# Lists of chosen rows for groups of 4, 4, 8 and 16 experts instead of four groups of 8

**Profiler page.** The page is one execution under the profiler, slowest core; times in us unless marked ns, Lnnn a source line. Parts: engine busy times, 40 slices in busy tenths (PEclk is TensorE's granted clock), DMA queues, the critical chain, the costliest instruction groups (busy, mean ns, idle before and its releaser), DMA issues.

```text
span 767.6 us, 17452 instructions
## 1 busy us (share of the span) xinstructions
PE 672.7 (88%) x5247; PEld 528.0 (69%) x5247; DVE 526.5 (69%) x1548; ACT 405.5 (53%) x1569; POOL 322.6 (42%) x339
## 2 busy tenths in 40 slices
PE   8799999999999999999888212699999999999992
PEld 4466666666666566666655101399999999999992
DVE  6764786767867678675899888776665676445441
ACT  2367777877778777787683565022222222222220
POOL 3443462444624446244112000436566565665633
PEclk9999999999999999999999655799999999999996
DMA  5600020200202002010001601159898999889921
GB/s 167 221 31 25 26 61 14 73 27 25 63 10 72 26 25 70 3 48 1 26 26 49 223 1 23 35 165 260 250 275 235 267 263 269 261 243 262 278 30 15
DMA packets 57723, 85.28 MB, mean 111 GB/s; under 512 B 11442, under 2 KB 28464, under 8 KB 57648
## 3 DMA queue, kind: packets, MB, share of 16 engines
q1 hardware_dynamic: 47456, 73.77, 29.4%
q0 software_dynamic: 9216, 9.76, 8.1%
q10 hardware_dynamic: 976, 0.89, 0.5%
HBM read 71.70 MB, written 12.69 MB: 110 GB/s over the span
## 4 chain that ended last, share of the span: by engine, by line
PE 54%; ACT 18%; DVE 16%; issue 7%; DMA 2%; POOL 1%; ACTq 1%; DVEq 0%; POOLq 0%
PE pair L991 19%; PE bank L1001 10%; ACT arena L1298 8%; DVE arena L1470 5%; PE pair L1623 5%; PE bank L1586 3%; PE pair L1632 2%; PE bank L1651 2%; ACT arena L561 2%; PE pair L1618 2%; ACT arena L1246 2%; PE bank L1013 2%; ACT arena L1286 1%; PE bank L1565 1%; DMA rows_out<-arena,slot_row 1%
## 5 line engine op out<-in xcount | busy, mean ns | idle before, releaser
L1298 ACT ACTIVATE arena<-pair,arena 112x112 f32<-112x112 f32 x512 | 175.5, 365 | 63.1 <-DVE arena L1470 58.3
L991 PE MATMUL pair<-arena,we 128*128 128x140 f32 x1024 | 138.2, 283 | 0.6 <-ACT arena L901 0.6
L881 POOL DMA_INDIRECT rows_out<-arena,slot_row x64 | 94.4, 1475 | 95.7 <-DVE arena L932 69.1
L991 PEld LDWEIGHTS pair<-arena,we 128*128 128x128 f32 x1024 | 128.5, 190 | 0.9 <-issue 0.9
L909 ACT ACTIVATE arena<-pair 128x140 f32<-128x140 f32 x160 | 45.8, 287 | 150.1 <-PE pair L991 98.1
L944 DVE SCALAR_TENSOR_TENSOR arena<-arena,pair 128x140 f32<-128x140 f32 x160 | 47.7, 298 | 94.7 <-ACT arena L909 49.0
L1298 ACT ACTIVATION_READ_ACCUMULATOR arena<-pair,arena 112x1 f32 x512 | 109.8, 215 | 0.0
L870 POOL DMA_INDIRECT arena<-rows,slot_row x64 | 62.7, 979 | 86.8 <-issue 86.8
L1001 PE MATMUL bank<-arena,we 128*128 128x140 f32 x512 | 83.4, 286 | 0.0
L1470 DVE TENSOR_REDUCE arena<-pair 112x8 f32<-112x896 f32 x64 | 68.9, 1077 | 18.3 <-PE pair L1623 17.6
L1632 PEld LDWEIGHTS pair<-tab,arena 112*112 112x112 f32 x512 | 51.6, 133 | 30.7 <-issue 28.7
(11 more groups left out here) (209 smaller groups left out, 1197.3 us busy)
## 6 DMA issues: line engine op xcount, KB each, us to landing
we<-w_experts_in SPq DMA_DIRECT2D x192, 256.0 KB
wa<-w_adapters_in SPq DMA_DIRECT2D x16, 384.0 KB
arena<-ctx_in SPq DMA_DIRECT2D x8, 448.0 KB, 4.5
arena<-x_in SPq DMA_DIRECT2D x8, 448.0 KB, 3.8
rows_out<-arena SPq DMA_DIRECT2D x8, 448.0 KB, 3.3
rows<-arena SPq DMA_DIRECT2D x8, 448.0 KB, 3.3
arena<-rows,slot_row POOLq DMA_INDIRECT x64
rows_out<-arena,slot_row POOLq DMA_INDIRECT x64
```

The costliest lines, as they stand in the source:

```text
L881: nc.gpsimd.indirect_dma_start(d["out"], bass.IndirectOffsetOnAxis(ap=slot_row[:, h, e:e + 1], axis=0), yr[e % 2][:, h, :], None, compute_ ...
L991: last = nc.tensor.matmul(banks[m % 4][:, part * CAP:(part + 1) * CAP], w[:, col0:col0 + 128], xet[j % 2][:, c, :], start=(c == 0), stop=( ...
L1298: last = nc.scalar.activation(pr[s % 2][:, j, :], banks[BS[s % 4]][0:T, j * T:(j + 1) * T], ACT.Exp, bias=nmx[s // 2 % 2][:, s % 2, j:j + ...
```

**Timings so far.**

| | us |
|---|---|
| median of three runs | 772.27 (768.41 to 773.79) |
| the profiled execution, its own time | 769.41 |
| its span | 767.6 |
| TensorE busy in the span | 672.7 |
| VectorE busy in the span | 526.5 |
| GpSimd busy in the span | 322.6 |
| TensorE busy from 500 to 700 us (200 us) | 199.4 |
| TensorE's wait ahead of the first matmul that places list rows, at expert 4 (L1026) | 0.6 |
| mean time of the two scans of 224 columns (L817 and L819) | 0.68 and 0.66 |

**Reference program.**

```python
    # x: 32 x 112 x 256
    x = x + tanh(g_xattn[0]) * attention(layernorm(x), ctx, ctx, ...)
    xf = layernorm(x).reshape(-1, 256)                       # T = 3584 rows
    h = gelu(concat([xf, stats(xf)]) @ r1_w.T + r1_b)
    probs = softmax(h @ r2_w.T)                              # T x 32
    topp, topi = top_k(probs, 2)
    score = where(routed, probs, -inf)                       # routed: in topi
    idx = argsort(-score, axis=0)[:cap].T                    # 32 x 140
    xe = xf[idx]
    gate, upv = split(einsum('eci,eji->ecj', xe, w_up), 2)   # 32 x 140 x 512
    ye = einsum('ecj,eoj->eco', silu(gate) * upv, w_down)
    out = zeros.at[idx].add(w * ye)
    # and an adapter of 128 for each pair of experts, on the same rows
    x = x + tanh(g_ffn[0]) * (out + adapters)
```

**Change tried.** The groups of experts for which a list is made have 4, 4, 8 and 16 experts, so that a partition of their lists covers 112, 112, 224 and 448 tokens. The later lists' parts are spread over other steps of the experts, five searches of the second list are made before the first expert, and the matmuls that place rows, and the writing of their result, stand within an expert and not between two. GpSimd fetches the first halves of experts 0 to 2, then their second halves, then both halves of expert 3; from then on it fetches expert e + 3 after adding expert e back, where it fetched e + 4. The diff, cut to its core:

```diff
-GE = 8
-LAST_ROUNDS = (11, 12)
-LISTS = NE // GE
-LCH = 128 // GE
-LB = NB // LCH
-LT = LB * T
-LIST_BANKS = (3, 6, 7, 7)
-
-
-LIST_STEPS = {1: [(e, k) for e in range(4) for k in (2, 3, 4, 4, 4)]}
-BASES_AT, PLACED_AT = {}, {4: 1}
-for _g in range(2, LISTS):
-    _e = 8 * _g - 12
-    LIST_STEPS[_g] = [(_e, 2)] + [(_e + 1, k) for k in (2, 3, 4)] + [(e, k) for e in range(_e + 2, _e + 8) for k in (2, 3, 4, 4)]
-    BASES_AT[_e + 1], PLACED_AT[_e + 8] = _g, _g
-LISTED = max(PLACED_AT)
-RANKS = 4
-LIST_AT = [(at, g, n + (RANKS if g == 1 else 0)) for g, steps in LIST_STEPS.items() for n, at in enumerate(steps)]
-assert all(len(steps) + (RANKS if g == 1 else 0) > RANKS + FINDS for g, steps in LIST_STEPS.items()) and LISTED % 4 == 0
+GROUP_OF = (4, 4, 8, 16)
+LISTS = len(GROUP_OF)
+FIRST_OF = [sum(GROUP_OF[:g]) for g in range(LISTS + 1)]
+assert FIRST_OF[LISTS] == NE
+LCH = [128 // n for n in GROUP_OF]
+LT = [NB // n * T for n in LCH]
+LIST_BANKS = (3, 6, 7, 2)
+
+LAST_ROUNDS = {11: (0,), 12: (1,), 13: (2, 3)}
+RANKS, FOUND_AHEAD = 4, 5
+LIST_PARTS = RANKS + FINDS + 1
+
+
+LIST_STEPS = {
+    1: [(e, k) for e in (0, 1) for k in (2, 2, 3, 3, 4, 4, 4)],
+    2: [(1, 4), (2, 4), (2, 4), (3, 2), (3, 3)] + [(3, 4)] * 4 + [(e, k) for e in (4, 5) for k in (2, 3, 3, 4, 4, 4, 4)],
+    3: [(6, 4), (7, 4), (8, 4), (8, 4)] + [(e, k) for e in range(9, 13) for k in (2, 3, 4, 4, 4)]}
+BASES_IN, PLACED_IN = {2: 2, 7: 3}, {2: 1, 6: 2, 14: 3}
+LISTED = 16
+STARTED = {1: RANKS + FOUND_AHEAD, 2: 0, 3: 0}
+LIST_AT = [(at, g, STARTED[g] + n) for g, steps in LIST_STEPS.items() for n, at in enumerate(steps)]
+assert all(STARTED[g] + len(steps) >= LIST_PARTS for g, steps in LIST_STEPS.items())
...
-        act.wait_ge(s_regrouped, 2)
+        act.wait_ge(s_regrouped, len(LAST_ROUNDS))
         for g in range(1, LISTS):
-            nc.scalar.copy(kept[:, g - 1, :], list_bank(g)).then_inc(s_second, 1)
+            nc.scalar.copy(kept[g], list_bank(g)).then_inc(s_second, 1)
...
-                n = LISTS // len(LAST_ROUNDS)
-                first = n * LAST_ROUNDS.index(r)
-                for g in range(first, first + n):
-                    for h in range(LCH // NCH):
-                        last = nc.tensor.matmul(list_bank(g), ways[:, WAY["regroup"] + g * PARTS_OF + h, :], live[DIGITS - 1][:, h * LT:(h + 1) * LT],
-                                                start=(h == 0), stop=((h + 1) * NCH == LCH))
+                for g in LAST_ROUNDS[r]:
+                    for h in range(PARTS_OF[g]):
+                        last = nc.tensor.matmul(list_bank(g), ways[:, WAY["regroup"][g] + h, :],
+                                                live[DIGITS - 1][:, h * LT[g]:(h + 1) * LT[g]],
+                                                start=(h == 0), stop=(h == PARTS_OF[g] - 1))
                 last.then_inc(s_regrouped, 1)
...
+            place_rows(0, h, banks[5 + h][0:HC, 0:GROUP_OF[0]])
 
     def list_bank(g):
-        start = LT * sum(bank == LIST_BANKS[g] for bank in LIST_BANKS[:g])
-        return banks[LIST_BANKS[g]][:, start:start + LT]
+        return banks[LIST_BANKS[g]][:, 0:LT[g]]
+
+    def place_rows(g, h, out):
+        nc.tensor.matmul(out, row_id[g][:, h * HC:(h + 1) * HC], lay[:, LAY[GROUP_OF[g]][0]],
+                         start=True, stop=True).then_inc(s_placed, 1)
 
     def list_bases(pe, g, out):
 
 
         pe.wait_ge(s_counted, g + 1)
-        nc.tensor.matmul(out, ways[:, WAY["before"], :], counts[:, g, 1:3], start=True, stop=False)
-        nc.tensor.matmul(out, ways[:, WAY["chunk"], :], counts[:, g, 0:2], start=False, stop=True).then_inc(s_base, 1)
+        n = GROUP_OF[g]
+        nc.tensor.matmul(out, ways[:, WAY["before"][n], :], counts[:, g, 1:3], start=True, stop=False)
+        nc.tensor.matmul(out, ways[:, WAY["chunk"][n], :], counts[:, g, 0:2], start=False, stop=True).then_inc(s_base, 1)
...
-        for part in range(RANKS):
-            list_part(dve, link, 1, part, kept[:, 0, :], banks[7][:, 0:2])
+        for part in range(RANKS + FOUND_AHEAD):
+            list_part(dve, link, 1, part, kept[1], banks[7][:, 0:2])
...
-        end = LT + (i + 1) * FIND
-        return nc.vector.max_index(at[g][:, i * FIND:(i + 1) * FIND], place[:, g, end - FIND:end], place[:, g, 0:end])
+        end = LT[g] + (i + 1) * FIND
+        return nc.vector.max_index(at[g][:, i * FIND:(i + 1) * FIND], place[g][:, end - FIND:end], place[g][:, 0:end])
...
         for h in range(2):
             pool.wait_ge(s_slot, h + 1)
-            for e in range(4):
+            for e in range(3):
                 fetch(e, h)
+        for h in range(2):
+            fetch(3, h)
         for e in range(NE):
             add(e)
-            if e + 4 < NE and (e + 4) % GE == 0:
-                pool.wait_ge(s_slot, 2 + (e + 4) // GE)
-            if e + 4 < NE:
-                fetch(e + 4, 0)
-                fetch(e + 4, 1)
+            if e + 3 in FIRST_OF[1:LISTS]:
+                pool.wait_ge(s_slot, 2 + FIRST_OF.index(e + 3))
+            if e and e + 3 < NE:
+                fetch(e + 3, 0)
+                fetch(e + 3, 1)
         pool.wait_ge(s_added, 32 * NE)
...
+                if listing and k == 3 and e in PLACED_IN:
+                    g = PLACED_IN[e]
+                    n = GROUP_OF[g]
+                    list_slots(dve, g, 0, banks[6][0:HC, 0:n])
+                    list_slots(dve, g, 1, banks[6][0:HC, n:2 * n]).then_inc(s_slot, 1)
                 for step, g, part in LIST_AT if listing else ():
                     if step == (e, k):
-                        list_part(dve, link, g, part, kept[:, g - 1, :], banks[6][:, 64:66])
-
-        def second_slots(e):
-            if e in PLACED_AT:
-                g = PLACED_AT[e]
-                list_slots(dve, g, 0, banks[6][0:HC, 0:GE])
-                list_slots(dve, g, 1, banks[6][0:HC, GE:2 * GE]).then_inc(s_slot, 1)
+                        list_part(dve, link, g, part, kept[g], banks[6][:, 64:66])
 
         for e in range(LISTED):
-            second_slots(e)
             expert(e, e % 4, e == 0, True)
-        second_slots(LISTED)
...
-        def place(e):
-
-            if e in BASES_AT:
-                pe.wait_ge(s_slot, 1 + BASES_AT[e])
-                list_bases(pe, BASES_AT[e], banks[6][:, 64:66])
-            if e in PLACED_AT:
-                g = PLACED_AT[e]
+        def later_lists(e):
+
+            if e in BASES_IN:
+                list_bases(pe, BASES_IN[e], banks[6][:, 64:66])
+            if e in PLACED_IN:
+                g = PLACED_IN[e]
+                n = GROUP_OF[g]
                 pe.wait_ge(s_found, 2 + g)
                 for h in range(2):
-                    nc.tensor.matmul(banks[6][0:HC, h * GE:(h + 1) * GE], row_id[g][:, h * HC:(h + 1) * HC],
-                                     lay[:, LAY["chunk"]], start=True, stop=True).then_inc(s_placed, 1)
+                    place_rows(g, h, banks[6][0:HC, h * n:(h + 1) * n])
 
         def four(i, loads, first, last_four, listing=False):
             for j in range(4):
                 e = 4 * i + j
-                if listing:
-                    place(e)
                 pe.wait_ge(w_sem[j], 16 * PIECES * loads)
                 if j % 2 == 0:
                     pe.wait_ge(a_sem[j // 2], 16 * loads)
                 pe.wait_ge(s_xet, e + 1)
                 for k in range(KD):
                     up(e, j, k)
+                    if listing and k == 2:
+                        later_lists(e)
                     if k == 0 and not (first and j == 0):
                         turn_back(e - 1, (j - 1) % 4)
                     if k >= 2:
@@ -1050,13 +1059,12 @@
 
 
         pe.wait_ge(s_slot, 2)
+        keep_warm(1, ident[0:T, 0:T], tab[0:T, 0:NT])
+        list_bases(pe, 1, banks[7][:, 0:2])
         keep_warm(3, ident[0:T, 0:T], tab[0:T, 0:NT])
-        list_bases(pe, 1, banks[7][:, 0:2])
-        keep_warm(2, ident[0:T, 0:T], tab[0:T, 0:NT])
         turn_rows(0, 0, 1)
         for i in range(LISTED // 4):
             four(i, i + 1, i == 0, False, True)
-        place(LISTED)
         with nc.tensor.Fori(LISTED // 4, NE // 4 - 1) as i:
             four(i, i + 1, False, False)
         four(NE // 4 - 1, NE // 4, False, True)
...
```

More of the change, by code:

```diff
@@ L122, in search_table @@
     return t
[L126 to L133, removed]
+LAYOUTS = sorted(set(GROUP_OF))
+LAY, LAY_COLS = {}, 0
+for _n in LAYOUTS:
+    LAY[_n] = (slice(LAY_COLS, LAY_COLS + _n), slice(LAY_COLS + _n, LAY_COLS + _n + 1))
+    LAY_COLS += _n + 1
+PARTS_OF = [n // NCH for n in LCH]
+REGROUP = sum(PARTS_OF)
+WAY = {"regroup": [sum(PARTS_OF[:g]) for g in range(LISTS)], "spread": REGROUP,
+       "chunk": {n: REGROUP + LISTS + 2 * i for i, n in enumerate(LAYOUTS)},
+       "before": {n: REGROUP + LISTS + 2 * i + 1 for i, n in enumerate(LAYOUTS)}}
+WAYS = REGROUP + LISTS + 2 * len(LAYOUTS)
 def lists_table():
@@ L139, in lists_table @@
     row = np.arange(128)
-    t[:, LAY["chunk"]] = (row[:, None] % GE) == np.arange(GE)[None, :]
```

(58 more changed lines are left out.)

**Effect.** New time over old: 0.9949, so faster.

The kernel with the change takes 767.72 us (median of 20 runs, 765.04 to 771.74), the kernel before 772.43 us (20 runs, 768.41 to 775.67). The ratio is 0.9949 with a 95% interval of 0.9930 to 0.9967, which is 3.9 us less (2.5 to 5.4); the two medians are 4.7 us apart. Timed once more beside the kernel before, on another chip, the changed kernel had a ratio of 0.9960 (0.9937 to 0.9982), 3.1 us less. The profiled execution took 767.05 us, with a span of 765.2 us, 2.4 us shorter than before.

What follows compares the result with a forecast made beforehand. TensorE was taken to bound from 500 us, before that a chain of VectorE lists, GpSimd fetches and TensorE. About 3.4 us plus 0.6 us gave 4.0 us saved, against 0.5 us: 768.5 us, 80% range 764.5 to 772.5 us.

Steps and rivals of the forecast that it cites:

- the shorter first list: Ahead of the first expert: 112 columns fewer make eleven searches 1.3 us and the ranking 0.95 us shorter, 2.25 us together.
- 18 x 0.12 + 0.95: Second halves' slots: 18 searches at 0.12 us less each plus 0.95 us from the ranking, given as 3.05 us earlier.
- The fetch order: GpSimd ahead of the first expert: one fetch fewer before expert 0's second half gives 1.25 us.
- The step that failed: TensorE after the slots: four unused matmuls instead of five shouldn't hold the first expert; no cost was counted.
- the forecast's 3.4: First expert's start: list and fetch order give 3.5 us, put at about 3.4 as second slots come just in time.
- Placing rows within an expert: At expert 4: placing rows within an expert saves TensorE's wait of 0.6 us.
- The price of the shorter fetch distance and the longer last list: Later experts: fetching three experts ahead, not four, and last-list searches of about 0.7 us each cost 0.5 us for both.
- The danger that the forecast named: Later experts: fetches land late behind weights, TensorE waits 0.3 us or more at each of 28; 8 us lost, about 777 us.

**Why the prediction was right, with one step wrong.**

In this part times near the first expert are counted from the end of the score search, in one profiled execution of each kernel. The changed kernel was profiled twice, and TensorE's clock rose late in the first execution and early in the second.

**What bounds the kernel** was read rightly: TensorE from 500 us on, and ahead of the first expert a chain of VectorE's list, GpSimd's fetches and TensorE. From 500 to 745 us TensorE is busy 244.9 of 245 us after the change. Of what the first execution gained after the search, 1.66 of 2.89 us lie ahead of the first expert, and 3.37 of 4.27 us in the second.

**The main cause of the gain is the shorter first list.** With 4 experts instead of 8 a partition of the list covers 112 tokens and not 224. The forecast was that VectorE would write the first halves' slots 2.25 us and the second halves' 3.05 us earlier. They came 2.16 and 2.21 us earlier. One search cost 0.11 us less (280 ns in place of 394). (The forecast's sum for the second, 18 x 0.12 + 0.95, is 3.11.) With only the group sizes set back to 8 the slots fell back to 10.50 and 15.15 us after the search, exactly as before, and the first expert started at 19.63 us, where the changed kernel had 17.43 us with the clock up in time: 2.20 us of the gain is the list. The timed runs agree in direction (a ratio to the kernel before of 0.9978 with the groups of 8, 0.9949 and 0.9960 with the change), but their intervals overlap.

**The fetch order**, three first halves ahead of expert 0's second half and not four, was priced at 1.25 us. With four first halves ahead again TensorE waited 0.88 us for rows and started the first expert 1.09 us later, in two executions whose clocks rose alike. It counts only when the clock rises early enough: that last step is worked out and not run.

**The step that failed** was that TensorE's unused matmuls after the slots, four instead of five, "shouldn't hold" the first expert. They did: in both executions of the changed kernel TensorE went from them to the turning of the rows without a wait for a DMA. In the first, the clock stood at 1.2 GHz until 16.7 us after the search, and the four matmuls ran from 13.21 to 18.15 us, 4.9 us, with the rows due at 16.2 to 16.7 us. The first expert started only 1.66 us earlier, not 3.4. In the second, with the clock risen at 13.2 us, they ran from 13.22 to 16.44 us, 3.2 us, and ended about when the rows came; the first expert started at 17.43 us, 3.37 us earlier than before, the forecast's 3.4. So the term is right where the clock rises early, and half is lost where it rises late.

The forecast had also left out that three other unused matmuls stand in front of the matmul that places the second halves' rows, and delay it at 1.2 GHz: VectorE idled 1.20 us there in both executions, where it had idled 0.44 us. In the kernel with two unused matmuls fewer, where the clock had risen by then, it idled 0.55 us and the slots came 2.86 us earlier than before, near the 3.05.

The rise isn't tied to the kernel's steps: with the same work on TensorE from the first placing matmul on, it came 4.0, 5.6, 5.7 and 9.3 us after that matmul in four executions. The Trainium skill (TensorE: Matmul & The Clock Gate, Part 1) says of the window that the clock's monitor looks at that it is "free-running" and doesn't start anew with the kernel. The same part of the Trainium skill gives the transition point a variation of 500 ns either way. The traces agree that the rise is not fixed to the kernel, but it moved by 5.3 us between them, and the measurement decides here.

**Placing rows within an expert** was to save the 0.6 us wait at expert 4. It did: the expert that waited took 9.06 us, and the one that places the same list now takes 8.34 us, where plain ones take 7.95 us. Three experts place rows before and after the change; over a plain expert they cost 1.70 us together before (9.06, 8.24 and 8.25 us) and 1.07 us after (8.34, 8.33 and 8.25 us).

**The price of the shorter fetch distance and the longer last list** was put at 0.5 us for both. The last list's searches took 0.63 to 0.77 us each (0.7 forecast) and VectorE was busy for 27.9 of the 32 us from 565 to 597 us; TensorE stayed busy all of 550 to 600 us, so they cost nothing. For the fetches, mostly 5.7 to 6.2 us lie between the start of an expert's second fetch and the turning of its rows, where it was 12.8 to 14.8 us before. Landing takes a median of 3.8 to 4.1 us from the start of the issue among the weights' transfers, and at most 5.7 to 6.6 us in the five executions with the shorter distance. So nearly all land in time. TensorE waited for rows in the later experts for 0 us in the first execution of the changed kernel, 0.30 + 0.20 us in the second, 0 us with groups of 8, 0.15 us with four first halves and 1.14 us with two unused matmuls fewer. The danger that the forecast named, a wait of 0.3 us or more in each expert, exists only as rare waits of up to a microsecond. The Trainium skill (DMA: Bandwidth & Descriptors, "Anatomy of one DMA") has a fixed part of about 2.0 us for a GpSimd DMA, constant whatever the size. On idle queues the traces have somewhat more, a median of 2.6 to 2.7 us from the start of the issue to landing, and among the weights 3.8 to 4.1 us, and the measurement decides here.

Taken together, saving and price nearly cancel: the turnings of experts 1 and 31 are 240.36, 240.64, 240.82, 241.02 and 241.65 us apart in the five executions with the changed experts, and 240.97 us before. The mean of the five is 240.90 us, and the forecast's 0.6 - 0.5 us fits that.

**The sum.** The forecast was 4.0 us less before that price of 0.5 (from 772.27 us that gives 768.8, not quite the 768.5 stated). The execution with the early clock gained 3.37 us ahead of the first expert, 0.15 us within the experts and 0.75 us at the end; the one with the late clock 1.66, 0.61 and 0.62 us. The timed runs gave 3.9 and 3.1 us. The part at the end was not forecast. It is 0.62 to 0.75 us in all five executions with changed fetches, also with the groups of 8, so it doesn't come from the list; its cause stays open, and there is one trace of the kernel before. It stands in for what the late clock takes away, so the closeness of the forecast is in part luck. It is not shown how often the clock rises late in the timed runs of either kernel. The shorter fetch distance, the placing and the fifth unused matmul were not set back one by one. By the times of the traces the fetch order could give its 1.09 us only because one unused matmul (0.8 us at 2.4 GHz) was taken out with it.

**What to carry to other kernels.**

Ahead of a stage that waits for the first result, size the first piece of work smaller than the others: half the columns of the first list gave 2.2 us of latency, and the longer last list ran in VectorE's idle time at no cost. When a dependency chain is shortened, look at what fills the wait on the other engine: matmuls that were there to keep the clock up become the limit themselves once the wait is shorter, and half as much again if the clock hasn't risen yet (four took 4.9 us and not 3.2). And take them out with care, as a gap of 2.3 us in front of the real work brought the lower clock back and made its first 24 matmuls 1.67 us longer.

**What the runs showed of the hardware.**

The moment of the clock's rise is not fixed to the work: with the same instructions on TensorE it came 4.0 to 9.3 us after they began. In the kernel with two unused matmuls fewer, TensorE was busy 0.15 us of the 2 us from 490 to 492 us of its trace; the clock then fell at 494 us, when the real matmuls had already begun, and 24 matmuls took 4.77 us instead of 3.10. So a gap is paid for after it, in the work that follows; this was seen in one execution. Fetches of 70 rows by GpSimd land 2.6 to 2.7 us (median) after the start of the issue on idle queues, and 3.8 to 4.1 us (median) beside the weight transfers, in single cases 6.6 us.
